# Four PSUM banks for each pair walk of a four-layer graph network, count matmuls with swapped operands, sums cleared by ScalarE, 16-bit list entries

## The edit

Every pair walk has four PSUM banks instead of two, and as many one-hot buffers. VectorE first adds step u and then makes the one-hots of step u + 4 (before: one-hots of u + 3, then the add); as the one-hots of a step come after the add that frees its bank, TensorE's own wait for the add is dropped, and the wait for the gathered rows stands on one of the two engines alone. The rotations give up two banks: y and u lie in the bank of `lt_ps`, and both products are issued half a level later than before. The list holds 16-bit entries, two to a word, so one register load serves two steps. The sums are cleared by ScalarE in five pieces from one zero column instead of by one VectorE memset. The count matmuls swap operands (weights 128 columns wide instead of 49, 49 moving columns instead of 128), so the counts come out by node within a tile and are no longer transposed.

```diff
--- before.py
+++ after.py
@@ -46,7 +46,8 @@
 PAIR_STEPS = 448
 PAIR_RING = 8
 NODE_BITS = 6
-PAIR_LEAD = 3
+PAIR_LEAD = 4
+ZERO_PIECES = 5
 REC = 10
 BLOCK = EDGE_TILES // 2
 NEVER = -(1 << 22)
@@ -173,10 +174,9 @@
         self.numbers = sb(name + "numbers", [P, P, T], BF16)
         self.oh_low, self.oh_high = sb(name + "oh_low", [P, 2, P, T], BF16), sb(name + "oh_high", [P, 2, NODE_TILES, T], BF16)
         self.zeros = sb(name + "zeros", [P, P], BF16)
-        self.counts = sb(name + "counts", [NODE_TILES, P], F32)
         self.sum_ps = ps(name + "sum_ps", [P, P], F32)
-        self.zeroed, self.oh_ready, self.counted, self.copied, self.turned = (sem(name + n) for n in (
-            "zeroed", "oh_ready", "counted", "copied", "turned"))
+        self.zeroed, self.oh_ready, self.counted, self.copied, self.totalled = (sem(name + n) for n in (
+            "zeroed", "oh_ready", "counted", "copied", "totalled"))
 
     def dve_begin(self, link, which):
         nc, k = self.nc, self.k
@@ -199,7 +199,7 @@
 
     def pe_begin(self, pe):
         pe.wait_ge(self.zeroed, 1)
-        self.nc.tensor.matmul(self.sum_ps[0:NODE_TILES, :], self.zeros[:, 0:NODE_TILES], self.zeros[:, :],
+        self.nc.tensor.matmul(self.sum_ps[:, 0:NODE_TILES], self.zeros[:, :], self.zeros[:, 0:NODE_TILES],
                               start=True, stop=True).then_inc(self.counted, 2)
 
     def pe_tiles(self, pe, g, b, first, last):
@@ -207,25 +207,26 @@
         if first == 0:
             pe.wait_ge(self.oh_ready, g + 1)
         for t in range(first, last):
-            ins = self.nc.tensor.matmul(self.sum_ps[0:NODE_TILES, :], self.oh_high[:, b, :, t], self.oh_low[:, b, :, t],
+            ins = self.nc.tensor.matmul(self.sum_ps[:, 0:NODE_TILES], self.oh_low[:, b, :, t], self.oh_high[:, b, :, t],
                                         start=False, stop=True, skip_group_check=True)
         if last == COUNT_TILES:
             ins.then_inc(self.counted, 1)
 
-    def pe_end(self, pe):
+    def pe_totals(self, pe):
+
         pe.wait_ge(self.copied, 1)
-        self.nc.tensor.transpose(self.sum_ps[:, 0:NODE_TILES], self.counts[:, :], self.k.ident[0:NODE_TILES, 0:NODE_TILES]
-                                 ).then_inc(self.turned, 1)
+        self.nc.tensor.matmul(self.sum_ps[0:NODE_TILES, 64:65], self.k.cnt[:, 0, :], self.k.ones[:, 0:1], start=True, stop=True
+                              ).then_inc(self.totalled, 1)
 
     def dve_end(self, dve, link, which):
         nc, k = self.nc, self.k
         dve.wait_ge(self.counted, COUNT_GROUPS + 2)
-        nc.vector.tensor_copy(self.counts[:, :], self.sum_ps[0:NODE_TILES, :]).then_inc(self.copied, 1)
-        dve.wait_ge(self.copied, 1)
+        nc.vector.tensor_copy(k.cnt[:, which, :], self.sum_ps[:, 0:NODE_TILES]).then_inc(self.copied, 1)
         if which == 0:
-            link(nc.vector.tensor_reduce(k.tile_counts[0:NODE_TILES, 0:1], self.counts[:, :], AX.X, ALU.add))
-        dve.wait_ge(self.turned, 1)
-        link(nc.vector.tensor_copy(k.cnt[:, which, :], self.sum_ps[:, 0:NODE_TILES]))
+            dve.wait_ge(self.totalled, 1)
+            link(nc.vector.tensor_copy(k.tile_counts[0:NODE_TILES, 0:1], self.sum_ps[0:NODE_TILES, 64:65]))
+        else:
+            dve.wait_ge(self.copied, 1)
 
 
 def destination_counts(nc, k):
@@ -457,7 +458,8 @@
     k.upper = sb("upper", [P, P], F32)
     k.cnt = sb("cnt", [P, 2, NODE_TILES], F32)
     k.tile_counts = sb("tile_counts", [P, 2], F32)
-    k.pair_list = sb("pair_list", [1, PAIR_STEPS + PAIR_LEAD], I32)
+    k.pair_words = sb("pair_words", [1, (PAIR_STEPS + PAIR_LEAD) // 2], I32)
+    k.pair_list = k.pair_words[:, :].bitcast(mybir.dt.uint16)
     k.pair_releases = sb("pair_releases", [1, PAIR_RING + PAIRS], I32)
     k.pair_n128 = sb("pair_n128", [P, PAIR_STEPS + PAIR_LEAD], F32)
     k.e_list = sb("e_list", [1, STEP_COLS], I32)
@@ -607,12 +609,13 @@
 
     RELAY_LAG = 4
 
-    def __init__(self, nc, k, sb, ps, sem, name, width, row, banks, slots=4):
-        self.nc, self.k, self.width, self.row, self.banks, self.slots = nc, k, width, row, banks, slots
-        self.list, self.releases, self.n128 = k.pair_list, k.pair_releases, k.pair_n128
+    def __init__(self, nc, k, sb, ps, sem, name, width, row, numbers_held):
+        self.nc, self.k, self.width, self.row, self.banks, self.numbers_held = nc, k, width, row, 4, numbers_held
+        self.words, self.releases, self.n128 = k.pair_words, k.pair_releases, k.pair_n128
         self.rows = sb(name + "rows", [P, PAIR_RING, 2, row])
-        self.s_mat = sb(name + "s", [P, slots, 2, P])
-        self.acc_ps = [ps(f"{name}acc{i}", [P, 512]) for i in range(banks)]
+        self.s_mat = sb(name + "s", [P, self.banks, 2, P])
+        self.zero1, self.zero1_ready = sb(name + "zero1", [P, 1]), sem(name + "zero1_ready")
+        self.acc_ps = [ps(f"{name}acc{i}", [P, 512]) for i in range(self.banks)]
         self.gathered = [sem(f"{name}gathered{r}") for r in range(PAIR_RING)]
         self.loaded = [sem(f"{name}loaded{r}") for r in range(PAIR_RING)]
         self.arrived, self.s_ready, self.summed, self.added, self.begun, self.freed, self.idx_ready = (sem(name + n) for n in (
@@ -658,33 +661,52 @@
 
     def entries(self, eng):
 
+
         held = {}
 
         def at(base, s):
-            if s not in held:
-                held[s] = eng.value_load(self.list[0:1, bass.ds(base + s, 1)], min_val=0,
-                                         max_val=((PAIRS - 1) << NODE_BITS) + NODE_TILES)
-            w = held[s]
-            pair, tile = w >> NODE_BITS, w & ((1 << NODE_BITS) - 1)
+            if s // 2 not in held:
+                held[s // 2] = eng.value_load(self.words[0:1, bass.ds((base + s // 2 * 2) // 2, 1)], min_val=0,
+                                              max_val=(((PAIRS - 1) << NODE_BITS) + NODE_TILES) * ((1 << 16) + 1))
+            w = held[s // 2] >> (16 * (s % 2))
+            pair, tile = (w >> NODE_BITS) & 511, w & ((1 << NODE_BITS) - 1)
             return (pair if isinstance(pair, int) else pair.with_bounds(min_val=0, max_val=PAIRS - 1),
                     tile if isinstance(tile, int) else tile.with_bounds(min_val=0, max_val=NODE_TILES))
         return at, held.clear
 
+    def one_hots(self, dve, base, s, pair, nodes):
+
+
+
+        if not self.numbers_held:
+            dve.wait_ge(self.arrived, pair + 1)
+        self.nc.vector.scalar_tensor_tensor(
+            self.s_mat[:, s % self.banks, :, :], self.k.iota[:, :].unsqueeze(1).to_broadcast([P, 2, P]), col(self.n128, base + s),
+            nodes.to_broadcast([P, 2, P]), ALU.add, ALU.is_equal).then_inc(self.s_ready, 1)
+
+    def zero(self, act, acc):
+
+        self.nc.scalar.copy(self.zero1[:, :], self.k.upper[:, 0:1]).then_inc(self.zero1_ready, 1)
+        act.wait_ge(self.zero1_ready, 1)
+        piece = acc.shape[1] // ZERO_PIECES
+        for n in range(ZERO_PIECES):
+            self.nc.scalar.copy(acc[:, n * piece:(n + 1) * piece], self.zero1[:, :].to_broadcast([P, piece])).then_inc(self.added, 1)
+
     def add(self, dve, acc, base, s, tile):
         dve.wait_ge(self.summed, base + (s + 2))
-        dve.wait_ge(self.added, base + (s + self.banks))
+        dve.wait_ge(self.added, base + (s + ZERO_PIECES))
         sums = acc[:, bass.ds(tile * self.width, self.width)]
         self.nc.vector.tensor_tensor(sums, sums, self.acc_ps[s % self.banks][:, 0:self.width], ALU.add).then_inc(self.added, 1)
 
     def sum(self, pe, base, s, pair):
-        pe.wait_ge(self.arrived, pair + 1)
+        if self.numbers_held:
+            pe.wait_ge(self.arrived, pair + 1)
         pe.wait_ge(self.s_ready, base + (s + 1))
-        pe.wait_ge(self.added, base + (s + 1))
         flat = self.rows[:, :, :, :].rearrange("p r j d -> p (r j d)")
         slot = pair & (PAIR_RING - 1)
         slot = slot if isinstance(slot, int) else slot.with_bounds(min_val=0, max_val=PAIR_RING - 1)
         for j in range(2):
-            last = self.nc.tensor.matmul(self.acc_ps[s % self.banks][:, 0:self.width], self.s_mat[:, s % self.slots, j, :],
+            last = self.nc.tensor.matmul(self.acc_ps[s % self.banks][:, 0:self.width], self.s_mat[:, s % self.banks, j, :],
                                          flat[:, bass.ds(slot * (2 * self.row) + j * self.row, self.width)],
                                          start=(j == 0), stop=(j == 1))
         last.then_inc(self.summed, 1)
@@ -826,7 +848,7 @@
     with phase(nc) as (sb, ps, sem):
         U = PAIR_STEPS // BESIDE
         idx = sb("p0_idx", [P, 2, 2 * PAIR_RING], I32)
-        walk = PairWalk(nc, k, sb, ps, sem, "p0_", D, D, banks=2)
+        walk = PairWalk(nc, k, sb, ps, sem, "p0_", D, D, numbers_held=True)
         rot = Rotation(nc, k, sb, ps, sem, "rm0_", k.spare)
         PER = -(-NODE_TILES // (BESIDE // 2))
         tile_i = sb("p0_tile_i", [P, EDGE_TILES], I32)
@@ -855,7 +877,6 @@
 
             @block.vector
             def _(dve):
```

(71 more changed lines are left out.)

## The computation

```python
edge_index = stack([src, dst])
h = maximum(_layernorm(x), 0); x = x + L0(h, W, edge_index)
h = maximum(_layernorm(x), 0); x = x + L1(h, edge_index, edge_weight, edge_attr_64, ...)
h = maximum(_layernorm(x), 0); x = x + L2(h, edge_attr_256, edge_index_t, ...)
h = maximum(_layernorm(x), 0); x = x + L3(h, edge_weight, src, dst)

# L0: degree-normalised sum over edges
msgs = (x @ W)[src] * (deg_inv_sqrt[src] * deg_inv_sqrt[dst])[:, None]
out = segment_sum(msgs, dst)
# L2: messages both ways, divided by the counts
msg_fwd = concatenate([H[heads], E], 1) @ W_fwd.T + b_fwd      # heads = src, tails = dst
msg_back = concatenate([H[tails], E], 1) @ W_back.T + b_back
agg = segment_sum(concatenate([msg_fwd, msg_back]), concatenate([tails, heads])) / counts[:, None]
out = _layer_norm(leaky_relu(agg) + H, ln_w, ln_b)
# L3: product of 100000 plane rotations of a 256 x 256 matrix, one after the other
ri, rj = mat[i], mat[j]
mat = mat.at[i].set(c * ri - s * rj); mat = mat.at[j].set(s * ri + c * rj)
out = x @ mat.T
```

## Baseline

| | before |
|---|---|
| median of 3 runs | 7430.97 us (7423.32 to 7431.12) |
| profiled execution: its time, its span | 7432.09 us, 7430.4 us |
| granted TensorE clock, mean | 0.875 |
| TensorE matmuls busy | 5609.3 us (75%) |
| VectorE busy | 4506.5 us (61%) |
| GpSimd busy | 4289.0 us (58%) |
| ScalarE busy | 1488.6 us (20%) |
| walk matmuls (L687), busy | 2278.8 us, x5376 |
| one walk gather on GpSimd, pass 0 / 3 / 2, mean | 1054 / 973 / 998 ns, 782 in each pass |

### Profiler output for the unedited kernel

The page is one execution under the profiler, slowest core; times in us unless marked ns, Lnnn a source line. Parts: engine busy times, 40 slices in busy tenths (PEclk is TensorE's granted clock), DMA queues, the critical chain, the costliest instruction groups (busy, mean ns, idle before and its releaser), DMA issues. The chain is left out here.

```text
span 7430.4 us, 132511 instructions
## 1 busy us (share of the span) xinstructions
PE 5609.3 (75%) x18739; PEld 3277.1 (44%) x18740; DVE 4506.5 (61%) x11156; ACT 1488.6 (20%) x4734; POOL 4289.0 (58%) x4503
## 2 busy tenths in 40 slices
PE   6426666665548999999999459999977888888643
PEld 4325445554334555555555323333344444444433
DVE  5577666664347777777777355555555655555455
ACT  0000000001115666666666200000011000000111
POOL 0276666664556777777777567777744665666000
PEclk9768888788778999999899779999988998999876
DMA  0232222224665666666666766666634665556111
GB/s 35 62 97 81 78 78 84 84 82 131 196 192 173 192 193 190 193 191 194 192 193 193 232 185 184 183 184 183 188 115 117 181 174 159 168 165 172 32 59 64
DMA packets 703516, 1086.27 MB, mean 146 GB/s; under 512 B 105773, under 2 KB 538221, under 8 KB 703166
## 3 DMA queue, kind: packets, MB, share of 16 engines
q0 software_dynamic: 224144, 644.50, 29.5%
q1 hardware_dynamic: 479150, 439.58, 21.0%
HBM read 924.58 MB, written 159.74 MB: 146 GB/s over the span
## 5 line engine op out<-in xcount | busy, mean ns | idle before, releaser
L687 PE MATMUL p_acc<-p_rows,p_s 128*128 x5376 | 2278.8, 564 | 329.7 <-DVE sums L677 236.9
L687 PEld LDWEIGHTS p_acc<-p_rows,p_s 128*128 128x128 f32 x5376 | 1028.8, 204 | 1341.1 <-issue 1271.8
L677 DVE TENSOR_TENSOR sums<-sums,p_acc 128x512 f32 (+1 forms) x1344 | 801.7, 597 | 661.5 <-PE p_acc L687 538.0
L851 POOL DMA_INDIRECT p_rows<-tab_y,p_idx x782 | 824.0, 1054 | 436.5 <-issue 246.0
L1516 POOL DMA_INDIRECT p_rows<-tab_h,p_rows x782 | 761.2, 973 | 490.9 <-DMA p_rows<-tab_sorted 289.0
L1180 POOL DMA_INDIRECT sums<-tab_kv,p_idx x832 | 836.0, 1005 | 334.4 <-issue 209.7
L2126 POOL DMA_INDIRECT p_rows<-tab_h,p_idx x782 | 780.6, 998 | 332.8 <-issue 255.2
L1315 PE MATMUL p_d<-p_wd,p_ea 65*128 65x512 f32 x1664 | 959.1, 659 | 0.0
L1214 DVE TENSOR_TENSOR p_qk<-p_sq,sums 128x256 f32<-128x256 f32 x832 | 352.6, 424 | 361.5 <-DMA sums<-tab_kv,p_idx 187.0
L594 POOL DMA_INDIRECT tab_sorted<-sums,p_pidx x416 | 439.3, 1056 | 204.0 <-issue 195.3
L594 POOL DMA_INDIRECT tab_sorted<-sums,n_pidx x371 | 387.0, 1043 | 283.6 <-DMA sums<-in_e_rows 153.8
(11 more groups left out here) (465 smaller groups left out, 7326.1 us busy)
## 6 DMA issues: line engine op xcount, KB each, us to landing
sums<-in_e_rows SPq DMA_DIRECT2D x787, 129.0 KB
p_rows<-tab_sorted SPq DMA_DIRECT2D x391, 258.0 KB
p_rows<-in_e_rows SPq DMA_DIRECT2D x391, 256.0 KB
p_ea<-in_ea_t SPq DMA_DIRECT2D x832, 32.5 KB
sums<-tab_kv,p_idx POOLq DMA_INDIRECT x832
tab_kv<-sums SPq DMA_DIRECT2D x7, 1792.0 KB, 8.9
n_x<-tab_x SPq DMA_DIRECT2D x14, 896.0 KB, 6.4
p_rows<-tab_y,p_idx POOLq DMA_INDIRECT x782
```

Of the source, the lines that this page charges most:

```text
L677: self.nc.vector.tensor_tensor(sums, sums, self.acc_ps[s % self.banks][:, 0:self.width], ALU.add).then_inc(self.added, 1)
L687: last = self.nc.tensor.matmul(self.acc_ps[s % self.banks][:, 0:self.width], self.s_mat[:, s % self.slots, j, :], flat[:, bass.ds(slot * ( ...
L851: pool.indirect_dma_start(out=walk.rows[:, u, j, 0:D], out_offset=None, in_=k.tab_y, in_offset=bass.IndirectOffsetOnAxis(ap=idx[:, half, 2 ...
```

## A guess before measuring

Coupled GpSimd, TensorE and VectorE were judged by who waits for whom, GpSimd's own issue limiting pass 0's gain to 196 us; 100 + 45 + 60 + 25 = 230 us gave about 7200 us, range 7070 to 7390 us.

## On the chip

New time over old: 0.9544, so faster.

| | before | after |
|---|---|---|
| median | 7431.05 us (7423.32 to 7438.08, 4 runs) | 7092.79 us (7086.96 to 7096.19, 4 runs) |
| ratio, 95% interval | | 0.9544 [0.9528, 0.9561] |
| span of the profiled execution | 7430.4 us | 7094.4 us |
| TensorE, VectorE, GpSimd busy | 5609.3, 4506.5, 4289.0 us | 5261.3, 4413.8, 4298.3 us |

What follows compares the result with a forecast made beforehand.

Steps and rivals of the forecast that it cites:

- sum of 230 us: Whole kernel: 100 us (pass 0), 45 us (pass 2), 60 us (pass 3) and 25 us (destination count) won, about 7200 us.
- banks and halved list loads in pass 0: Walk of pass 0: four banks end TensorE's waits for adds, VectorE's list loads halve; 100 us, bounded by 196 us.
- the counts: Destination count, 784 matmuls ahead of everything: spacing falls from 0.233 to an estimated 0.20 us, 25 us less.
- the moved y product: Walk of pass 3: y half a level later ends TensorE's 43.5 us of waits for the updated matrix.
- 60 us term: Walk of pass 3: later y, list loads ahead of the one-hots and earlier release of rows together win 60 us.
- The forecast's strongest rival: Both counts: weight load grows from 168 to 439 ns unhidden, each loses 161 us, about 7550 us; slower overall: 0.08.
- 45 us: Walk of pass 2: from GpSimd's 85.0 us of waits for unsummed ring slots, including VectorE's clear, 45 us won.
- list loads: Walk of pass 3: they sit in the 173.8 us ahead of the one-hots; part of the 60 us.
- late release of rows: Walk of pass 3: a part of GpSimd's 288.7 us behind row loads; within the 60 us.

## Review

### Why the forecast held in its range, and where its reasons failed

The forecast was 7200 us (7070 to 7390) and the kernel took 7092.79 us, so the direction and the range held. The reasons behind the number were largely others than the measured ones. That the sum of 230 us stayed within reach of the measured 338 us is in good part luck: 100 us had been put down to banks and halved list loads in pass 0, where the banks gave nothing measurable, and the counts and the moved y product, forecast far too small, filled the gap.

Three parts carry the 338 us: the moved products (126 us by themselves), the turned counts (117 us by themselves) and the halved list loads (85 us when taken out again). They do not simply add up, as products and loads overlap in pass 0.

**The main cause is the later y product.** The kernel before with only y and u moved went from 7431.57 to 7305.14 us, 126 us of the 338. Put back in a kernel with two walk banks and all the rest of the change, the old order cost 186 us. The two products were never moved one without the other; that it is y rests on the trace of the kernel before, where TensorE stood 99.5 us for the updated matrix ahead of y and 3.7 us ahead of u over the whole kernel. The forecast had this as one part, 43.5 us of waits in pass 3, of a 60 us term. That was the length of one wait and not what hangs on it. The timeline of the kernel before shows it once in full (start, length, engine, line, what it does, idle before and releaser):

```profile
6212.11 0.39 PE L2052 MATMUL rm_d_ps<-rm_tt,rm_x 128*128 128x128 f32 x2
...
6212.63 0.69 DVE L1954 TENSOR_TENSOR rm_t<-rm_t,rm_d_ps 128x512 f32<-128x512 f32 x1 [1.01 <-PE rm_d_ps L2052]
6213.23 0.68 DVE L1955 TENSOR_TENSOR rm_tt<-rm_tt,rm_d_ps 128x512 f32<-128x512 f32 x1
...
6213.83 0.68 DVE L1902 TENSOR_TENSOR rot_m<-rot_m,rm_u_ps 128x512 f32<-128x512 f32 x1
...
6214.57 1.55 PE L2013 MATMUL rm_y_ps<-rot_m,by_step 128*128 128x256 f32 x4 [2.07 <-DVE rot_m L1902]
...
6215.91 4.56 PE L687 MATMUL p_acc<-p_rows,p_s 128*128 x7
...
6219.41 0.69 DVE L677 TENSOR_TENSOR sums<-sums,p_acc 128x512 f32 x1 [3.91 <-PE p_acc L687]
```

TensorE has made the d products and comes to y, which reads the matrix that VectorE has yet to update, after two other adds of 512 columns. TensorE stands for 2.07 us, with walk steps behind the y product that need nothing of it. Behind the stand its granted clock is lower (columns: busy of PE, PEld, DVE, ACT, POOL with counts, granted clock, DMA share, GB/s):

```profile
6205.30:6209.00 3.70, 3.70 (x10) 1.57 (x9) 1.79 (x5) 0.00 (x0) 2.74 (x4) 1.00 0.66 186
6212.50:6214.50 2.00, 0.00 (x0) 0.00 (x0) 1.87 (x4) 0.00 (x0) 1.70 (x2) 1.00 0.74 223
6214.60:6216.00 1.40, 1.40 (x5) 0.84 (x5) 0.90 (x3) 0.00 (x0) 1.04 (x1) 0.69 0.36 97
6216.00:6218.40 2.40, 2.40 (x4) 1.08 (x4) 0.00 (x0) 0.37 (x1) 1.86 (x2) 0.50 0.37 104
```

The clock is given as a share of full speed: 1.00 in the stand, 0.69 behind it and then 0.50. Four y matmuls take 1.55 us and seven walk matmuls 4.56 us; and now VectorE, which let TensorE stand, stands 3.91 us itself for the next bank. So one wait shows in three places. The first two are TensorE's own time; the third costs something only where VectorE binds as well. Over pass 3, whose walk matmuls run from 5690 us, the groups of TensorE say the same, the kernel before (5690 to 6908 us) and with only y and u moved (5645 to 6787 us):

```profile
L687 PE MATMUL p_acc<-p_rows,p_s 128*128 x1791 | 839.3, 618 | 14.2 <-DVE sums L677 8.6 <-issue 3.0 <-SPq L653 1.9
...
L2013 PE MATMUL rm_y_ps<-rot_m,by_step 128*128 128x256 f32 x112 | 43.6, 528 | 43.5 <-DVE rot_m L1902 43.5
```

```profile
L687 PE MATMUL p_acc<-p_rows,p_s 128*128 x1792 | 826.1, 610 | 11.4 <-DVE sums L677 7.0 <-issue 2.6 <-SPq L653 1.6
...
L2014 PE MATMUL rm_lt_ps<-rot_m,by_step 128*128 128x256 f32 x112 | 28.8, 380 | 0.0
```

The wait falls by 43.5 us, the same y matmuls by 14.8 us, the same walk matmuls by 13.2 us: 71.5 us, beside 76 us by which the walk of pass 3 became shorter (1218 and 1142 us). TensorE was busy 1050 of 1218 us there, so what it was spared showed nearly in full. VectorE's stands for TensorE fell too, from 124.1 to 45.4 us, but it was busy only 731 of the 1218 us. Issued half a level later, y finds its matrix ready, as VectorE updates it ahead of the walk steps of its own that come next. No part of the shared bank shows: with two walk banks and y and u moved the ratio to the kernel before was 0.9559 with the products in the shared bank and 0.9560 with them in banks of their own.

The forecast counted this wait in pass 3 alone. It stood in pass 0 of the kernel before as well (500 to 1700 us):

```profile
PE rm_y_ps L2013 <- DVE rot_m L1902: 45.0, 21, 3.1
```

There y and u moved by themselves gave 38 us.

**The banks were the forecast's largest reason, and failed.** It read TensorE's 236.9 us of waits for adds, most of it in pass 0, and gave pass 0 100 us for their removal together with the halved list loads. With two banks instead of four in the changed kernel, TensorE again stood 200.8 us for adds in pass 0, and the kernel took 7105.44 instead of 7092.79 us, within the measurement's uncertainty. The waits had only moved. With four banks TensorE stands in pass 0 (390 to 1560 us) for other work of VectorE:

```profile
PE p_acc L709 <- DVE p_s L683: 98.2, 95, 2.8
PE rm_d_ps L2066 <- DVE rm_x L1960: 67.4, 33, 4.1
PE rm_lx_ps L2056 <- DVE rm_tt L1971: 16.4, 22, 1.8
```

With two banks the wait for the one-hots (`p_s`) is 9.0 us and the other two are absent. So these waits of TensorE in pass 0 were slack: it could only run ahead of a VectorE that had its work still to do. Every kernel here has at least two banks for each walk, so what the second is worth shows in no run; the third and fourth gave no measurable gain (7092.79 against 7105.44 us).

**The halved list loads were folded into that term, and are the part of it that is real.** With a load for each step put back, the changed kernel took 7178.37 us, 85 us more, 75.5 of them in pass 0. Over the three walks VectorE then makes 1532 loads instead of 766 (the kernel before made 1485), some 305 ns each, in the same stream as its adds and one-hots. But the gain needs the moved products: with loads halved, the new order of add and one-hots, two banks and y and u as before, pass 0 took 1318.6 us, against 1309.4 us in the kernel before. Moved products without halved loads gave pass 0 38 us, both together, with the rest, 90 us. So the two are worth more together than by themselves. VectorE's waits in pass 0 show why. First the kernel before (480 to 1740 us), then the changed kernel with two banks and y and u as before (370 to 1700 us):

```profile
DVE p_s L872 <- issue: 209.2, 381, 1.8
DVE sums L677 <- PE p_acc L687: 32.8, 34, 3.2
```

```profile
DVE sums L699 <- PE p_acc L710: 164.2, 93, 3.9
DVE p_s L683 <- issue: 147.1, 221, 1.1
```

The time without work ahead of the one-hots, where the list loads lie, fell by 62 us, but VectorE then stood 131 us more for TensorE, which was itself held up ahead of y for 69.1 us. With y and u moved too, VectorE's stand was 90.4 us.

**The counts were mis-sized in both places.** The forecast took 0.20 us a matmul for the destination count, 25 us less, and nothing for the source count beside pass 2. Turned round by themselves they gave 117 us: 94 us in the destination count, where the spacing went from 0.233 to 0.114 us, and about 31 us in the stretch with pass 2. After the change the destination count is bound by VectorE's one-hots:

```profile
L210 PE MATMUL dc_sum_ps<-dc_oh_high,dc_oh_low 128*128 128x49 bf16 x784 | 82.4, 279 | 12.2 <-DVE dc_oh_high L196 12.2
...
L194 DVE TENSOR_TENSOR dc_oh_low<-dc_numbers,dc_low 128x2048 bf16<-128x2048 bf16 x49 | 60.0, 1224 | 8.4 <-PE dc_sum_ps L210 8.1 <-DVE dc_high L189 0.3
...
L196 DVE TENSOR_TENSOR dc_oh_high<-dc_numbers,dc_high 128x784 bf16<-128x784 bf16 x49 | 27.5, 560 | 0.0
```

60.0 + 27.5 = 87.5 us of VectorE in the 89 us of the count, so what the matmuls alone could do is not seen. The forecast's strongest rival had feared that the weight load would grow with its columns from 168 to 439 ns. It fell: 128 strided bf16 columns load in 148 ns, 49 in 168 ns. No run here shows why the wider load is the shorter one.

**Pass 2 was right in size and wrong in cause.** 45 us were forecast from GpSimd's wait for TensorE, put down to the banks and to the clearing of the sums; the stretch with passes 1 and 2 became 36 us shorter. TensorE was full: from 4330 to 5200 us it had 640.6 us of walk and 207.2 us of count matmuls and 25 us of waits ahead of them, and the turned count alone shortened the stretch by 31 us. After that GpSimd's own issue is the likely limit: with only the counts turned round, its gathers and the time in which it waited for nothing were 645.1 + 232.1 us of 900.

**Pass 3 was given 60 us and won 104.** Besides y, the forecast named list loads (5 us when undone) and the late release of rows behind GpSimd's 288.7 us of waits. Over the whole pass they fell from 289.0 to 190.0 us with the whole change and to 205.8 us with only y and u moved (the 157.2 us further up leave out the first wait, of 32.6 us), so for the most part they are a consequence. That VectorE's former wait for later rows ahead of a finished bank had held pass 3 up is ruled out, at least with four banks: with the one-hots ahead of the add again, pass 3 was 9.5 us shorter and not longer, and the kernel took 7075.36 us, so the new order of the two may even cost some microseconds. Nor was it TensorE's wait for the rows, which put back left the ratio at 0.9544.

**The clearing by ScalarE was not run by itself.** The head beyond the count is 12 us shorter than with only the counts turned round (369.1 and 381.1 us), which is about the 10.7 us of VectorE's memset ahead of pass 0. In pass 2 VectorE's first add stood 13.8 us for ScalarE's pieces, so there only a part of the 21.4 us memset can have been won. How much the clearing explains of the 16 us of pass 3 that are left beside y (83 us) and the loads (5 us) stays open.

### What to carry to other kernels

Where one engine works two jobs in turn, look for an instruction that waits while what stands behind it could run, and move it behind that work; its price here was the wait (43.5 us in pass 3), the slower matmuls behind it (28.0 us in pass 3, at a clock that was down to 0.50 in the stretch shown) and, where the partner engine had little slack, the wait that it sent on to that engine (VectorE's stands in pass 0, 164.2 against 90.4 us). A long row of waits says little before it is known that its engine binds in that stage: here 200.8 us of them in pass 0 came and went for 12 us in the whole kernel, and 43.5 us of another kind in pass 3 stood for more than 80. For two one-hots of unequal width, try both as weights, and measure the spacing of the matmuls rather than the length of one: here the length fell from 413 to 278 ns and the spacing from 233 to 114 ns.

### What the runs showed that was not expected

- A bf16 weight load of 128 strided columns took 148 ns and one of 49 columns 168 ns, and the matmul spacing halved, 0.233 to 0.114 us, with the wider weights and 49 moving columns instead of 128.
- A register load from SBUF took a median of 305 ns on VectorE and 302 ns on TensorE; 766 fewer of them on VectorE and 672 fewer on TensorE were worth 85 us, with the unpacking of two entries from a word left in both kernels.
- A stand of 2.07 us before the y product in a stretch where TensorE was otherwise busy was followed by a granted clock of 0.50 from 6216.0 to 6218.4 us, and of 1.00 again from 6218.6 to 6220.0 us.
